# The order of GpSimd's work in the head of layer 1, and one small operation moved to VectorE

**Trace summary.** One profiled execution on the slowest core, in us unless ns is written; L12 is line 12 of the kernel. 1 busy time (PEld: TensorE's weight loads), 2 busy tenths in 40 slices (PEclk: granted clock), 3 DMA queues, 4 the chain that ended last, 5 costly groups with the idle time before them and its releaser, 6 DMA issues. The chain is left out here.

```text
span 686.7 us, 10916 instructions; the slowest of 8 cores (683.7 to 686.7 us)
## 1 busy us (share of the span) xinstructions
PE 616.2 (90%) x3861; PEld 504.0 (73%) x3861; DVE 519.6 (76%) x830; ACT 397.1 (58%) x813; POOL 408.2 (59%) x286
## 2 busy tenths in 40 slices
PE   9998689679978988897788879899999999999997
PEld 6665476457656756674567666788999999999997
DVE  6699999999999999999999995796434244333354
ACT  2767756986798678768866865653314234124143
POOL 3199989889998999899899983684000000000000
PEclk9999989999999999999899999999999999999999
DMA  8345546555553545265656710400000000000000
GB/s 184 64 122 116 112 93 116 94 95 91 116 96 93 100 107 96 73 113 106 164 137 148 137 38 0 105 1 1 2 14 13 1 14 2 14 14 1 14 10 19
DMA packets 38694, 48.68 MB, mean 71 GB/s; under 512 B 7152, under 2 KB 37872, under 8 KB 38384
## 3 DMA queue, kind: packets, MB, share of 16 engines
q1 hardware_dynamic: 35520, 44.36, 32.2%
q10 hardware_dynamic: 3120, 3.62, 1.7%
HBM read 45.90 MB, written 2.06 MB: 70 GB/s over the span
## 5 line engine op out<-in xcount | busy, mean ns | idle before, releaser
L947 POOL TENSOR_TENSOR drive<-du,brow 128x1152 f32<-128x1152 f32 x95 | 252.0, 2654 | 22.7 <-DVE du L1065 9.3
L1054 DVE TENSOR_TENSOR_SCAN hst<-far,drive 128x385 f32<-128x385 f32 x192 | 174.1, 941 | 3.0 <-POOL prod L920 1.8
L734 ACT ACTIVATE far<-delta,aneg 128x384 f32<-128x384 f32 x192 | 111.3, 587 | 41.2 <-DVE hst L1054 39.0
L509 PE MATMUL gather<-ident,prod 128*128 128x128 f32 x864 | 113.5, 278 | 14.1 <-ACT gather L734 14.0
L509 PEld LDWEIGHTS gather<-ident,prod 128*128 128x128 f32 x864 | 101.3, 144 | 26.2 <-issue 12.4
L1367 POOL TENSOR_SCALAR trs<-tmv 96x3 f32<-96x3 f32 x16 | 5.8, 366 | 191.0 <-DVE tmv L1736 190.6
L920 POOL TENSOR_TENSOR prod<-hst,crow 128x384 f32<-128x384 f32 x96 | 89.8, 936 | 14.2 <-DVE hst L1054 14.1
L1038 DVE TENSOR_TENSOR prod<-hst,cps 128x768 f32<-128x768 f32 x96 | 89.1, 928 | 2.5 <-DVE hst L1054 2.5
L1051 DVE TENSOR_TENSOR_SCAN hst<-gather,carry,drive 128x384 f32<-128x384 f32 x80 | 79.8, 998 | 5.2 <-PE gather L509 4.8
L734 ACT ACTIVATE gather<-delta,aneg 128x384 f32<-128x384 f32 x96 | 56.3, 586 | 36.2 <-DVE hst L1051 36.0
L504 PE MATMUL cps<-low,pick_r 128*128 128x384 f32 x96 | 49.0, 510 | 27.6 <-DVE prod L1038 27.2
(11 more groups left out here) (248 smaller groups left out, 1321.4 us busy)
## 6 DMA issues: line engine op xcount, KB each, us to landing
brow<-rows_dram SPq DMA_DIRECT2D x96, 192.0 KB, 4.0
crow<-crows_dram SPq DMA_DIRECT2D x96, 192.0 KB, 4.2
out_dram<-x_a SPq DMA_DIRECT2D x8, 144.0 KB, 1.8
weights<-wmm_dram ACTq DMA_DIRECT2D x1, 1024.0 KB, 8.3
weights<-wkt_dram ACTq DMA_DIRECT2D x1, 1024.0 KB, 6.4
x_a<-x_dram SPq DMA_DIRECT2D x1, 936.0 KB, 8.5
out_dram<-x_b SPq DMA_DIRECT2D x8, 72.0 KB, 2.0
weights<-wmt_dram ACTq DMA_DIRECT2D x1, 512.0 KB, 7.4
```

Of the source, the lines that this page charges most:

```text
L509: return nc.tensor.matmul(gather_flat[:, bass.ts(b, P)], src[:, b % ND, bass.ts(b // ND, P)], ident[:], is_transpose=True, start=(s == 0 a ...
L734: nc.scalar.activation(decay[m], delta[:, par, m, :], ACT.Exp, scale=aneg[:, m, s:s + 1]).then_inc(decayed.sem, 1)
L947: nc.gpsimd.tensor_tensor(drive[:, t % RING, :, 1:], du[:], brow[:, t % RING, :].unsqueeze(1).broadcast_to([P, ND, TC]), ALU.mult).then_in ...
L1054: nc.vector.tensor_tensor_scan(hst[:, s % RING, m, :], far[:, m // 2, 0:1 + TC], drive[:, s % RING, m, :], 0.0, ALU.mult, ALU.add).then_in ...
```

**Timings so far.**

| what | before |
|---|---|
| median of 3 runs | 688.42 us (688.18 to 688.98) |
| profiled execution, its time | 688.54 us |
| its span (slowest core; all cores 683.7 to 686.7) | 686.7 us |
| granted TensorE clock of the cores | 0.985 to 0.988 |
| busy over the span: PE, DVE, ACT, POOL | 90%, 76%, 58%, 59% |

**Computes.**

```python
    # layer 0, its end
    m = fused.mean(axis=(2, 3), keepdims=True)
    v = fused.var(axis=(2, 3), keepdims=True)
    x = x + (fused - m) * jax.lax.rsqrt(v + EPS)
    # layer 1, its head
    xn = layer_norm(x.transpose(0, 2, 3, 1), norm1_g, norm1_b)   # over the 192 channels
    xw = get_window(xn)                                          # 4x4 windows: 16 places x 192
    xw = xw @ sedenion_full_weight(w_sed)
    # ... gelu, projection, residual, layer norm, MLP, residual
```

**Change tried.** GpSimd's two later quarters of layer 0's finish move from step 1, between the scales of groups 0 and 1, to steps 2 and 3, behind the scales of groups 1 and 2. The eight weight sums move from one a step in steps 2 to 9 to two a step in steps 4 to 7. For group 0 alone the addition of eps to the variance is done by VectorE instead of GpSimd.

```diff
             def rstd(q):
 
                 n, r = step_of(q), order[q] % 2
-                pool.wait_ge(tmv_set.sem, tmv_set.after(n, q))
-                nc.gpsimd.tensor_scalar(trs[:, r, 0], tmv[:, r, :, 1], EPS, 1.0, ALU.add, ALU.mult).then_inc(tve.sem, 1)
+                if q != "H0":
+                    pool.wait_ge(tmv_set.sem, tmv_set.after(n, q))
+                    nc.gpsimd.tensor_scalar(trs[:, r, 0], tmv[:, r, :, 1], EPS, 1.0, ALU.add, ALU.mult).then_inc(tve.sem, 1)
                 pool.wait_ge(tve.sem, tve.after(n, q))
                 nc.gpsimd.tensor_tensor(trs[:, r, 1], trs[:, r, 0], half[0:BL], ALU.pow).then_inc(trs_set.sem, 1)
...
             for t in H_STEPS:
                 if given(group_at(t, STATS)):
                     rstd(f"H{group_at(t, STATS)}")
-                if t == 1:
-                    finish_layer0(2), finish_layer0(3)
-                if 2 <= t < 10:
-                    weight_sums(t - 2)
+                if t in (2, 3):
+                    finish_layer0(t)
+                if 4 <= t < 8:
+                    weight_sums(2 * t - 8), weight_sums(2 * t - 7)
                 if t == 7:
                     input_sums(0)
             input_sums(1)
...
                 for j in range(NB):
                     last = nc.vector.bn_aggr(tmv[:, r2, j, :], tst[:, j, :])
                 last.then_inc(tmv_set.sem, 1)
+                if q == "H0":
+                    dve.wait_ge(tmv_set.sem, tmv_set.after(n, q))
+                    nc.vector.tensor_scalar(trs[:, r2, 0], tmv[:, r2, :, 1], EPS, None, ALU.add).then_inc(tve.sem, 1)
```

**Predicted.** Layer 1's head was taken as nearly filled by VectorE, GpSimd, then TensorE, its end shifting the kernel's end equally; 0.4 us gained, 0.7 us lost, about 0.3 us slower: 688.7 us, 687.4 to 690.0 us in 8 of 10 cases.

**After the run.** The kernel needs nearly the same time, 0.25% more.

The changed kernel takes 690.53 us (median of 20 runs) against 688.55 us before (20 runs): 1.0025 times the time before, 95% interval 1.0018 to 1.0032, so 0.25% slower by that ratio; the two medians are 1.98 us apart.

A forecast was written before the change was run, and what follows sets the result against it.

The forecast's parts named there:

- The gain at the front: Front of layer 1's head: VectorE's 0.65 us wait before normalising group 1 goes, a gain of about 0.4 us.
- The small operation on VectorE: Group 0, front of the head: moving the small addition off GpSimd gives nothing and costs VectorE some 0.25 us.
- The hold at the end: Normalising group 6: two weight sums of 0.72 us before the input sums, not one, hold VectorE 0.7 us longer.
- The backlog: GpSimd from 446 us: doubled weight sums pile up, input sums end 1.4 us later or more; kernel 690.0 us.

**Why the prediction was wrong.**

The prediction said no change that counts: 688.7 us, within 687.4 to 690.0 us, made of 0.4 us gained at the front of the head and 0.7 us lost at its end. The kernel took 690.53 us.

**The main cause.** The pairing of the weight sums puts two of them and the two first input sums in one unbroken row on GpSimd (1.4 + 2.75 us), and VectorE's first normalising pass of group 6 stood until that row ended. TensorE waited 2.67 us for it instead of 1.16 us (2.13 to 2.67 us over the cores, 1.16 to 1.65 us before). On the six cores that kept their clock this costs about half a microsecond net of the front's gain (head 42.79 us instead of 42.33). On two of eight cores in the profiled execution the head took 45.19 us, 2.86 us more than before: GpSimd's row ended 1.2 us later there, counted from the start of the head, and TensorE then ran at half clock, so that 18 instructions took 1.7 us longer (3.91 us against 2.23 us). The metric is the slowest core. That it mostly takes one of these two is inferred, from a loss of 1.98 us in all where the six others lost 0.46 us; the heads of the other executions were not read. With the weight sums put back to one a step, and everything else of the change kept, the kernel took 687.79 us (0.9989 of before); with the pairing alone it took 691.07 to 693.10 us (1.0055), with seven cores at half clock; and with the pairing kept but the input sums moved out of the row it took 686.20 us (0.9967).

**The gain at the front: right, a little small.** It was to be 0.4 us, the wait of 0.65 us for group 1's scale less what the small operation costs VectorE. The heads without the pairing are 0.56 us shorter than before (41.77 against 42.33 us). The source was as said: with the quarters of layer 0's finish moved alone, the head was as short (41.70 us).

**The small operation on VectorE gives nothing: right.** Its cost was put at 0.25 us; it took 0.17 us there, and 41.70 us without it against 41.77 us with it shows no gain.

**The hold at the end: right in kind, undersized.** One more weight sum of 0.72 us in front of the input sums was priced at 0.7 us for the passes of group 6. They grew from 2.68 us (2.66 to 2.86 us over the cores) to 3.34 to 4.34 us. What the pairing costs by the heads, on the six cores that kept their clock, is 1.02 us (42.79 us against 41.77 us with one sum a step). Of this 0.56 us are paid by the front's gain; net the six cores lost 0.46 us, where 0.3 us was forecast, so this term alone would have kept the time inside the range. The price counted one weight sum more, the one right in front of the input sums. Counted over the whole head two more stand ahead of them (eight instead of six, 1.4 us), since the pairs begin later but end sooner, and GpSimd's gaps took up only a part: from the start of the head to the end of the first two input sums it is 33.05 us with one weight sum a step and 34.09 us in the changed kernel (medians of eight cores; 33.62 us before).

**The step that failed: a longer wait was priced as a wait only.** Nothing in the sum allowed for TensorE's clock, which was 1.00 all through the head before. In the changed kernel cores 1 and 7 show 0.50 in the products behind group 6, and the 18 instructions take 3.91 us instead of 2.23 us. With 9 products that nothing reads put in the wait, and nothing else altered, the clock stayed at 1.00 on all cores, the median head was 42.82 us, and the kernel was at 1.0002 of before [0.9988, 1.0017] instead of 1.0025 [1.0018, 1.0032]. The longest head, on the one core where both waits of the fallen cores came again, was 43.69 us instead of 45.19 us, so the half clock is worth about 1.5 us there. Most of the loss was the clock, as far as four runs with these products show it. The sum also followed one core, where the end is set by the worst of eight.

**The backlog: named as the way to a slower end, and the cores that fell had it.** The prediction's way to 690.0 us was that paired weight sums pile up behind the scales and the input sums end 1.4 us later or more; its price had no clock in it either. On cores 1 and 7 they ended 1.2 us later. There the pair before group 5's scale took 3.23 us, where it took 1.69 to 2.00 us on the other six; VectorE's own operations ran without a gap beside it. Core 1:

```profile
453.67 3.23 POOL L1394 TENSOR_TENSOR wsum<-weights 128x256 f32<-128x256 f32 x2
...
453.85 1.24 DVE L1747 TENSOR_SCALAR xt<-xt,tmv,trs 96x192 f32<-96x192 f32 x3
...
455.01 0.68 DVE L1723 TENSOR_TENSOR x_a<-fn_a,x_a 128x288 f32<-128x288 f32 x1
455.62 0.68 DVE L1723 TENSOR_TENSOR x_b<-fn_b,x_b 64x288 f32<-64x288 f32 x1
...
456.23 0.87 DVE L1734 BATCH_NORM_STATS2 tst<-xt 96x6 f32<-96x192 f32 x3
...
458.16 1.77 DVE L1747 TENSOR_SCALAR xt<-xt,tmv,trs 96x192 f32<-96x192 f32 x3 [0.72 <-POOL trs L1370]
```

Group 5's scale was then 0.72 us late, and TensorE's weight load waited 0.87 us there ahead of the 2.88 us before group 6 (by the rows of the products 0.73 and 2.67 us). Both cores that fell to half clock had these two waits; of the other six five had the second one alone (2.35 to 2.88 us), and one had 0.54 us in front of it. With the pairing alone, the seven cores that fell had 0.73 to 1.27 us and 2.60 to 2.88 us, the one that did not had 0.45 and 2.87 us. Why the pair takes 3.23 us on some cores only was not tested.

On the hold itself the Trainium skill (SBUF — State Buffer, section "SBUF: two separate sides") says that GpSimd and a VectorE instruction that works in a two-port mode, or with two inputs in SBUF, share a pair of ports under an exclusive lock, held for a whole instruction. The trace agrees that the one stands while the other runs, and shows more than that: the first pass of group 6 took 2.10 us before, and 3.36 us (core 0) and 3.76 us (core 1) after, and stood not until the running GpSimd instruction ended but until the whole row of them did, the input sums included. That the ports are the mechanism was not tried apart; what the runs show is that the pass shortens when the row does.

**What to carry to other kernels.**

Where two engines hold each other up, look at the row of instructions that one of them runs without a gap, and where in the other's list it falls; work that nobody needs soon goes behind the last hand-over, and here that, with the 0.56 us of the front, was worth 2.3 us (688.5 to 686.2 us) although no instruction had less to do. Price a longer wait of TensorE twice, once as a wait and once as the clock that may come with it, and on eight cores take the core on which the waits fall together. An early gain came through whole here while the later row was left as it was (0.56 us); what is put in front of the later hand-over is priced by itself, with the delays that it inherits.

**What the runs showed of the hardware that was not expected.**

- A VectorE pass that takes 0.37 us alone took 3.36 us (core 0) and 3.76 us (core 1): it stood from within a weight sum of GpSimd until both input sums were done, and got no turn between them. It works the other way too: beside unbroken VectorE operations one weight sum of 0.72 us on GpSimd took 2.54 us (cores 1 and 7).
- After waits of TensorE's weight load of 0.87 us (before group 5) and 2.88 us (before group 6) the granted clock was 0.50 for some 3 us, then 1.00 again; on cores with the second wait alone, or with 0.54 us in front of it, it stayed at 1.00, and so it did after 0.86 us alone (with the input sums moved). Products of no use in the wait kept it up on a core with the first wait (2.13 us of them).
- One product of fp32 128x128 by 80 columns is two matrix instructions and took 0.23 us; 18 of them took 4.14 us.
